# Mixing, projection, second norm and router of a gated layer, worked by pairs of tiles

**Trace summary.** The page is one execution under the profiler, slowest core; times in us unless marked ns, Lnnn a source line. Parts: engine busy times, 40 slices in busy tenths (PEclk is TensorE's granted clock), DMA queues, the critical chain, the costliest instruction groups (busy, mean ns, idle before and its releaser), DMA issues. The chain is left out here.

```text
span 2842.8 us, 37424 instructions
## 1 busy us (share of the span) xinstructions
PE 1651.4 (58%) x12894; PEld 1255.2 (44%) x12894; DVE 1754.3 (62%) x3052; ACT 921.4 (32%) x1810; POOL 876.5 (31%) x765
## 2 busy tenths in 40 slices
PE   4887876001221224699999799999477771005230
PEld 2444444001221224699999677776255551004220
DVE  3999998695000000455655377776899998999026
ACT  1666665001110113233333167776122220003110
POOL 0445455000000000334433233332445540053646
PEclk8888888555555555899999899999555555559675
DMA  2334333311113112644444355552455541003168
GB/s 66 119 115 138 115 127 123 94 31 31 31 31 82 34 31 84 133 86 87 88 88 87 73 124 126 125 126 66 145 178 176 183 150 35 0 9 111 54 159 265
DMA packets 588346, 279.10 MB, mean 98 GB/s; under 512 B 410656, under 2 KB 579392, under 8 KB 587904
## 3 DMA queue, kind: packets, MB, share of 16 engines
q1 hardware_dynamic: 568672, 242.52, 32.5%
q0 software_dynamic: 8416, 21.28, 2.6%
q10 hardware_dynamic: 11072, 12.91, 1.3%
HBM read 175.34 MB, written 101.25 MB: 97 GB/s over the span
## 5 line engine op out<-in xcount | busy, mean ns | idle before, releaser
L675 PE MATMUL pf<-band,vst 94*128 94x64 f32 x512 | 124.2, 424 | 488.1 <-issue 373.5
L675 PEld LDWEIGHTS pf<-band,vst 94*128 94x128 f32 x512 | 114.0, 328 | 498.6 <-issue 493.7
L470 DVE SCALAR_TENSOR_TENSOR acc<-proj,cw,acc 128x512 f32<-128x512 f32 x288 | 275.9, 958 | 43.6 <-ACT acc L401 36.8
L921 DVE MEMSET state<- 128x512 f32 x1 | 0.5, 485 | 470.9 <-PEq L89 470.9
L312 PE MATMUL pP<-hT,wqkv 128*128 128x512 f32 x384 | 220.3, 703 | 75.6 <-ACT acc L401 50.3
L1228 POOL TENSOR_TENSOR sq<-br 128x1024 f32<-128x1024 f32 x64 | 121.2, 1894 | 250.3 <-DMA ht<-hT_d 250.3
L620 POOL MEMSET vwin<- 30x256 f32 x4 | 1.2, 301 | 575.9 <-DMA vwin<-qkv_d 575.9
L990 POOL TENSOR_TENSOR kx<-kqv,rk 128x512 f32<-128x512 f32 x64 | 72.1, 1127 | 331.4 <-DMA tc<-tinv_d 326.6
L642 ACT ACTIVATE fo<-pf 128x256 f32<-128x256 f32 x64 | 24.6, 384 | 390.8 <-PE pf L675 390.8
L1497 POOL TENSOR_TENSOR pr<-br,weight 128x1024 f32<-128x1024 f32 x64 | 123.6, 1933 | 53.1 <-DMA br<-qkv_d 53.0
L312 PEld LDWEIGHTS pP<-hT,wqkv 128*128 128x128 f32 x384 | 75.9, 220 | 142.6 <-issue 56.7
(11 more groups left out here) (232 smaller groups left out, 4943.7 us busy)
## 6 DMA issues: line engine op xcount, KB each, us to landing
qkv_d<-tm SPq DMA_DIRECT2D x64, 512.0 KB, 3.0
br<-qkv_d SPq DMA_DIRECT2D x256, 128.0 KB, 2.5
kqv<-qkv_d SPq DMA_DIRECT2D x256, 96.0 KB, 2.9
br<-fir_d SPq DMA_DIRECT2D x128, 128.0 KB, 2.8
br<-delta_d SPq DMA_DIRECT2D x128, 128.0 KB, 2.7
vwin<-qkv_d SPq DMA_DIRECT2D x32, 376.0 KB
xw<-in_x SPq DMA_DIRECT2D x16, 512.0 KB, 6.0
hT_d<-hT SPq DMA_DIRECT2D x16, 512.0 KB, 4.3
```

The costliest lines, as they stand in the source:

```text
L470: dve.scalar_tensor_tensor(acc[:, m % 2, :], proj[:, m, w0 + tap:w0 + tap + WIN], cw[:, m, tap:tap + 1], acc[:, m % 2, :], ALU.mult, ALU.a ...
L675: mm = pe.matmul(pf[:, par, g * BLK:(g + 1) * BLK], vst[:, par, g, :], band[:, par, g, :], start=True, stop=True)
```

**Timings so far.**

| | before |
|---|---|
| median of 3 runs | 2845.93 us (2845.45 to 2849.93) |
| profiled execution | 2844.71 us, span 2842.8 us |
| granted TensorE clock, mean over the span | 0.727 |
| busy: TensorE, VectorE, ScalarE, GpSimd | 58%, 62%, 32%, 31% |

**Computes.**

```python
    mod = (_silu(L0_c) @ L0_wmod).reshape(L0_c.shape[0], 6, 1, -1)
    sa, ca, ga, sb, cb, gb = (mod[:, 0], ..., mod[:, 5])      # per batch and channel
...
        # end of the attention
        o = sum((w[..., i:i + 1] * branches[i] for i in range(4)))
        o = o * jax.lax.rsqrt((o * o).mean(-1, keepdims=True) + 1e-05) * onorm_w   # by heads of 64
        return o.reshape(b, l, NH * DV) @ Wo
...
    x = x + ga * _L0_attn_ref(h, ...)
    h = _layernorm(x, axis=-1) * (1 + cb) + sb
    x = x + gb * _L0_ffn_ref(h, L0_ffn_gate_w, L0_ffn_experts)
...
        # the ffn: gate logits, Sinkhorn, the top 256 tokens of each of 8 experts, one matrix for each expert
        gate_logits = jnp.einsum('bhnd,hde->bhne', xh, gate_w)
        gates = sinkhorn(gate_logits)
        gv, idx = jax.lax.top_k(g, m)
        routed = xh[bi, hi, routed_indices]
        out = jnp.einsum('bhmei,ehio->bhmeo', routed, experts4) * hard_gates[..., None]
        y = jnp.zeros_like(xh).at[bi, hi, routed_indices].set(out)
```

**Patch.** The mixing stage works by pairs of tiles, 32 of them. The sum over the four branches becomes two additions of contiguous halves. The gate row `ga` is multiplied into four copies of `Wo` at the start, one for each batch; the residual is added straight from PSUM by VectorE, into an `x2` that stays on chip for all tokens. The second norm's scaling and shift run on ScalarE, and its modulation (`cb`, `sb`) moves behind the transpose, where it is a scale and a bias by partition in the copy from PSUM. DRAM gets the unmodulated norm `xn`, the experts gather that and modulate in their own copy (two halves of 128 columns), and the output stage takes `x2` from SBUF. Small additions of an epsilon move into ScalarE's square roots. Buffers have two or three slots of a pair.

```diff
 def modulation(k):
-            for w in range(2):
+            for w, r in enumerate((0, 1, 3, 4)):
...
+                dve.tensor_scalar(sc2T[:, :, w, :], pcol[:, 2 + w, :, :].rearrange("p m b -> p b m"), float(w), None, ALU.add)
...
 def mix_and_route(k):
+    PAIRS = TILES // 2
+        br = k.sb(st, "br6", [P, 3, NBR, 2, C])
+        xt = k.sb(st, "xt", [P, 3, 2, C])
+        pr = k.sb(st, "pr", [P, 2, 2, NBR, C])
+        half = k.sb(st, "halfsum", [P, 2, 2, 2, C])
+        mix = k.sb(st, "mix", [P, 3, 2, C])
...
+        xn = k.sb(st, "xn2", [P, 3, 2, C])
...
         def sync():
-                    sp.dma_start(k.h2_d[t * P:(t + 1) * P, :], h2[:, s, :]).then_inc(h2_out[s].sem, 16)
-                    sp.dma_start(k.x2_d[t * P:(t + 1) * P, :], x2[:, s, :]).then_inc(x2_out[s].sem, 16)
+            for u in range(PAIRS + 5):
+                g, s = u, u % 3
+                if ok(g):
+                    if g >= 3:
+                        sp.wait_ge(*weighed.at(2 * (g - 2)))
+                    for n, src in enumerate((k.qkv_d[3], k.fir_d, k.delta_d, k.qkv_d[2])):
+                        sp.dma_start(br[:, s, n, :, :], tiles(src, g)).then_inc(br_in[s].sem, 16)
+                g, s = u - 2, (u - 2) % 3
+                if ok(g):
+                    if g >= 3:
+                        sp.wait_ge(*x2_ready.at(g - 2))
+                    sp.dma_start(xt[:, s, :, :], tiles(a["x"], g)).then_inc(xt_in[s].sem, 16)
+                g, s = u - 5, (u - 5) % 3
+                if ok(g):
+                    sp.wait_ge(*xn_ready.at(g + 1))
+                    sp.dma_start(tiles(k.xn_d, g), xn[:, s, :, :]).then_inc(xn_out[s].sem, 16)
 
         def tensor():
+            for u in range(PAIRS + 5):
+                # four parts, each with its waits: transposes of on (pair u - 3), of xn (u - 5),
+                # projection with wog[:, g // PPB, j, :] (u - 3), router (u - 5)
...
         def scalar():
+                g, s = u - 3, (u - 3) % 2
+                    act.activation(oT[:, s, :, :], pO[:, s, :, :], ACT.Copy).then_inc(oT_kept.sem)
+                g, s = u - 5, (u - 5) % 2
+                    for j in range(KT):
+                        i = act.activation(h2T[:, s, j, :], pH2[:, s, j, :], ACT.Identity, bias=sc2T[:, b, 0, j:j + 1],
+                                           scale=sc2T[:, b, 1, j:j + 1])
+                g, s = u - 4, u % 2
+                    act.activation(rs[:, s, :, 0], mv[:, s, :, 1], ACT.Sqrt, bias=eps[:, 1:2]).then_inc(rooted2.sem)
+                g, s = u, u % 2
+                    act.activation(msq[:, s, :, :], mix[:, g % 3, :, :], ACT.Square).then_inc(squared.sem)
+                g, s = u - 1, (u - 1) % 3
+                    act.activation(rr[:, s, :, :], rr[:, s, :, :], ACT.Sqrt, bias=eps[:, 0:1], scale=1.0 / D).then_inc(rooted.sem)
+                g, s = u - 4, u % 2
+                    act.wait_ge(*shift.at(g + 1))
...
+                    for t in range(2):
+                        i = act.activation(xn[:, g % 3, t, :], x2[:, 2 * g + t, :], ACT.Identity, bias=rs[:, s, t, 1:2],
+                                           scale=rs[:, s, t, 0:1])
 
         def vector():
-                    dve.tensor_reduce(mix[:, s, :], pr[:, s, :, :].rearrange("p n c -> p c n"), AX, ALU.add).then_inc(mixed.sem)
+            for b in range(B):
+                dve.tensor_tensor(wog[:, b, :, :], wo[:, :, :], rows[:, 0, b, :].unsqueeze(1).broadcast_to([P, KT, C]),
+                                  ALU.mult).then_inc(wo_gated.sem)
+            for u in range(PAIRS + 6):
+                # in this order: gates (pair u - 6), then
+                g, s = u - 4, u % 2
+                    dve.wait_ge(*projected.at(g + 1))
+                    dve.tensor_tensor(x2[:, 2 * g:2 * g + 2, :], pW[:, s, :, :], xt[:, g % 3, :, :], ALU.add).then_inc(x2_ready.sem)
+                # reciprocal rr (u - 2)
+                g, s = u, u % 2
+                    dve.tensor_tensor(half[:, s, :, :, :], pr[:, s, :, 0:2, :], pr[:, s, :, 2:4, :], ALU.add).then_inc(halved.sem)
+                # two bn_stats (u - 4), on = mix * rr (u - 2), two bn_aggr (u - 4)
+                    dve.tensor_tensor(mix[:, g % 3, :, :], half[:, s, :, 0, :], half[:, s, :, 1, :], ALU.add).then_inc(mixed.sem)
+                # reciprocal rs (u - 4), which waits for ScalarE's root; sum of msq by heads (u - 1); shift (u - 4)
 
         def gpsimd():
-                    pool.tensor_tensor(x2[:, s, :], x2[:, s, :], xt[:, s, :], ALU.add).then_inc(x2_ready.sem)
+            for g in range(PAIRS):
+                pool.wait_ge(*br_in[g % 3].at(16 * NBR * (g // 3 + 1)))
+                if g >= 2:
+                    pool.wait_ge(*halved.at(g - 1))
+                # the product pr of each of the two tiles, as before
...
 def experts_and_out(k):
-                dve.wait_ge(*xr_in[s].at(16 * (t // 4 + 1)))
-                dve.tensor_tensor(y[:, s, :], y[:, s, :], xr[:, s, :], ALU.add).then_inc(added.sem)
+                dve.tensor_tensor(y[:, s, :], y[:, s, :], x2[:, t, :], ALU.add).then_inc(added.sem)
...
-                    pool.indirect_dma_start(hg[:, s, :], None, k.h2_d,
+                    pool.indirect_dma_start(hg[:, s, :], None, k.xn_d,
...
-                        act.activation(hgT[:, s, :], pT8[:, s % 2, 0:C], ACT.Copy).then_inc(hgT_kept.sem)
+                        b = (u - 3) // NE
+                        for j in range(KT):
+                            i = act.activation(hgT[:, s, j * P:(j + 1) * P], pT8[:, s % 2, j * P:(j + 1) * P], ACT.Identity,
+                                               bias=sc2T[:, b, 0, j:j + 1], scale=sc2T[:, b, 1, j:j + 1])
+                        i.then_inc(hgT_kept.sem)
...
-                sp.dma_start(xr[:, s, :], k.x2_d[t * P:(t + 1) * P, :]).then_inc(xr_in[s].sem, 16)
```

More of the change, by code:

```diff
@@ L97, in modulation @@
     new = k.sig.new
-    ident, ones, blockdiag, causal, parity, rows, scT = k.ident, k.ones, k.blockdiag, k.causal, k.parity, k.rows, k.scT
+    ident, ones, blockdiag, causal, parity, rows, scT, sc2T = k.ident, k.ones, k.blockdiag, k.causal, k.parity, k.rows, k.scT, k.sc2T
     with ExitStack() as st:
@@ L151, in tensor @@
             pe.wait_ge(*silu.at(1))
-            for w in range(2):
+            for w, r in enumerate((0, 1, 3, 4)):
                 for m in range(KT):
                     for j in range(KT):
-                        i = pe.matmul(pcol[:, w, m, :], wmod[:, j, w * C + m * P:w * C + (m + 1) * P], cs[:, j, :],
+                        i = pe.matmul(pcol[:, w, m, :], wmod[:, j, r * C + m * P:r * C + (m + 1) * P], cs[:, j, :],
                                       start=(j == 0), stop=(j == KT - 1))
@@ L1288, in mix_and_route @@
     new = k.sig.new
-    ident, weight, onorm, gates, rows = k.ident, k.weight, k.onorm, k.gates, k.rows
+    ident, weight, onorm, gates, rows, x2, sc2T = k.ident, k.weight, k.onorm, k.gates, k.rows, k.x2, k.sc2T
+    PAIRS = TILES // 2
+    PPB = PAIRS // B
     with ExitStack() as st:
         wo = k.sb(st, "wo", [P, KT, C])
+        wog = k.sb(st, "wog", [P, B, KT, C])
         gw = k.sb(st, "gw", [P, KT, NE])
[L1293 to L1308, removed]
-        pg = k.ps(st, "pg", [P, 2, 512])
[L1310 to L1323, removed]
@@ new lines, in mix_and_route @@
+        eps = k.sb(st, "eps", [P, 2])
+        br = k.sb(st, "br6", [P, 3, NBR, 2, C])
[3 more added lines that the diff above has]
+        mix = k.sb(st, "mix", [P, 3, 2, C])
+        msq = k.sb(st, "msq", [P, 2, 2, C])
+        rr = k.sb(st, "rr", [P, 3, 2, H])
+        on = k.sb(st, "on", [P, 2, 2, C])
+        oT = k.sb(st, "oT", [P, 2, KT, 2 * P])
+        bn = k.sb(st, "bn", [P, 2, 2, 6])
+        mv = k.sb(st, "mv", [P, 2, 2, 2])
@@ new lines, in mix_and_route, with per_slot @@
+        rs = k.sb(st, "rs", [P, 2, 2, 2])
+        xn = k.sb(st, "xn2", [P, 3, 2, C])
+        h2T = k.sb(st, "h2T", [P, 2, KT, 2 * P])
+        pO = k.ps(st, "pO", [P, 2, KT, 2 * P])
+        pW = k.ps(st, "pW", [P, 2, 2, C])
+        pH2 = k.ps(st, "pH2", [P, 2, KT, 2 * P])
+        pg = k.ps(st, "pg", [P, 2, 512])
+        weights, eps_set, wo_scaled, wo_gated = new(32), new(2), new(1), new(B)
+        def per_slot(n, slots):
+            return [new(16 * n * len(range(s, PAIRS, slots))) for s in range(slots)]
@@ new lines, in mix_and_route @@
+        br_in, xt_in, xn_out = per_slot(NBR, 3), per_slot(1, 3), per_slot(1, 3)
+        weighed, halved, mixed, squared, sums = new(2 * PAIRS), new(PAIRS), new(PAIRS), new(PAIRS), new(PAIRS)
+        rooted, inverse, normed = new(PAIRS), new(PAIRS), new(PAIRS)
+        o_up, oT_kept, projected, x2_ready = [new(PAIRS) for _ in range(4)]
+        stats, mean_var, rooted2, inverse2, shift, xn_ready = [new(PAIRS) for _ in range(6)]
+        h2_up, h2T_kept, routed, kept = [new(PAIRS) for _ in range(4)]
@@ L1325, in sync, with ok, tiles @@
+        def ok(g):
+            return 0 <= g < PAIRS
+        def tiles(x, g):
```

(182 more changed lines are left out.)

104 lines of the change are left out of this document (3 added, 101 removed).

**Outcome.** The kernel now needs 1.4% more time.

| | before | after |
|---|---|---|
| median of 4 runs | 2847.93 us (2845.45 to 2850.28) | 2885.62 us (2884.8 to 2889.4) |
| ratio after / before | | 1.0135, 95% interval 1.0118 to 1.0153 |
| span of the profiled execution | 2842.8 us | 2887.3 us |
| granted TensorE clock, mean | 0.727 | 0.723 |

What follows compares the result with a forecast made beforehand. VectorE was taken to set the mixing stage's pace, with TensorE's low clock as the other limit. The terms, 2846 - 105 + 8 - 10 = 2739 us, gave a prediction of 2740 us, range 2708 to 2782.

Steps and rivals of the forecast that it cites:

- 105 us faster in the mixing stage: Mixing stage: about 105 us less, leaning to a TensorE clock between low and high, mostly high; 126 or 75 less at the ends.
- splitting the copy: Expert loop: splitting its ScalarE copy in two adds an estimated 0.25 us for 32 tiles, 8 us more.
- the loop's period at the high clock, 1.97 us: Expert loop: its period is 1.97 us, of which 0.82 us is not matmul.
- only 32 of the 64 tiles: Experts: the split copy's added 0.25 us was counted for 32 tiles, 8 us in all.
- the period from VectorE's and TensorE's work: Mixing stage: VectorE sets about 6.4 us a pair if TensorE gets the high clock, TensorE 8.0 us at the low.
- VectorE's 5.8 us a pair: Mixing stage: VectorE's new work for a pair, 1.23 + 2.77 + 0.86 + 0.96 = 5.8 us on paper.
- TensorE's granted clock in the mixing stage: Mixing stage: TensorE, then nearly unbroken, was expected between the low clock (0.52 granted) and the high, mostly high.
- The output stage: Last stage: one of three equal DMA streams, the residual's reload, goes; GpSimd's gathers bound it next; 10 us less.
- 0.52 ns a column: Mixing stage: VectorE's cost by column, taken from two rows, with 0.16 us an instruction.
- 0.43 us for 256 columns: Mixing stage: estimate for each of VectorE's two statistics of a pair, from the costs by column and instruction.
- The strongest way to be slower: Mixing stage: engines run one after another with two or three buffers, 12 us a pair, time near 2895 us; slower 0.03.

**Why the prediction was wrong.**

The kernel was forecast at 2740 us, 105 us faster in the mixing stage; it took 2885.62 us, 38 us more than before.

**The main cause is the experts' copy from PSUM.** The change made it two copies of 128 columns with a scale and a bias, because the experts now modulate what they gather. Put alone into the kernel before, these two copies took it from 2848 to 2928 us; the changed kernel with one plain copy took 2806 us. So the edit costs 80 us, more than the whole difference, and without it the change would have been faster by 1.6% (ratio 0.9843).

**How the copy costs that much.** The forecast put splitting the copy at "an estimated 0.25 us for 32 tiles, 8 us more", with no row of the trace behind the 0.25 us; measured, the term is 80 us. Three things in that step failed.

- The size. Two copies take 0.81 us where one took 0.38, 0.43 us more a tile, since a half with its two operands takes 453 ns and the whole took 377 ns. The Trainium skill (ScalarE: Activation LUTs, What ACT_TABLE_LOAD costs) says that an activation has a fixed part beside 0.833 ns a column, and that each scale or bias operand by partition adds about 93 ns. The trace agrees in kind: an estimate from these figures, the fixed part 186 ns, gives 399 ns and 479 ns; measured were 377 and 453.
- The clock. The forecast took the loop's period at the high clock, 1.97 us, as given. The copy lies in a ring of TensorE and ScalarE: expert product, copy of the product (at the low clock the next transposes end about as late), copy of the next input, next product. Before, TensorE began the loop at its lower level, 2.08 us for four matmuls, with one tile every 2.8 to 3.0 us, and rose to a granted 1.00, 1.15 us for four and 1.97 us a tile. With the two copies a tile took 3.40 us, TensorE stood still for 0.90 us of each, and the granted clock stayed at 0.50 through both halves. With a spare matmul in that gap, and both copies left in, the clock came to 1.00, the loop to 2.39 us and the kernel to 2822 us. So the clock costs about 64 us and the copies themselves 16 us. The Trainium skill (TensorE: Matmul & The Clock Gate, Part 1) has it that "the default state is throttled, and activity releases the throttle"; these runs agree, with 0.50 where TensorE stood still for 0.90 of 3.40 us and 1.00 with the spare matmul in that gap.
- The place. The forecast let only 32 of the 64 tiles pay, the second half of the experts; before, the first half ended under the top-k search. At 3.40 us a tile the first half no longer ended under the top-k search, and the second started 38 us later, counted from the start of that search.

TensorE's busy share did not tell any of this: in the expert loop it was 73% (14.62 of 20 us, granted 0.50) in the changed kernel, and 67% (13.49 of 20 us, granted 1.00) before.

**The mixing stage gained 36 us, not 105.** Two steps failed.

- The forecast took the period from VectorE's and TensorE's work and did not follow the load queue. One queue of SyncE loads the branches and stores the norm, in program order, and the store of one pair's norm stands before the load of the pair six behind it. That norm is ready only when VectorE has finished the step in which it sums the pair two ahead of that load, so the load started late, and GpSimd waited 136 of 250 us for the branches (3.3 us before the change). With loads of the residual and stores moved two steps later in that queue, and nothing else, the stage took 258 us instead of 305 and the kernel 2843 instead of 2886 us.
- VectorE's 5.8 us a pair were priced from a product in Sinkhorn, 692 ns for 512 columns, where GpSimd does nothing. With the queue mended a pair took 7.57 us with VectorE busy all the time: the norm's product took 1985 ns and the second half sum 2263 ns, each beside one of GpSimd's products of 2164 ns. With GpSimd's product cut to an eighth both took 0.72 us and a pair 4.8 us, so the 2.8 us that these two lost are the whole difference between 4.8 and 7.57 us. The sum itself was sound: there the thirteen instructions add up to 5.7 us, and a pair takes less because each starts some 0.07 us before the recorded end of the one ahead. The Trainium skill (SBUF — State Buffer, SBUF: two separate sides) says that GpSimd and an instruction of VectorE with two SBUF inputs take turns at a shared pair of ports, the later one standing still until the other is done. The trace agrees: with the queue mended each of the two ended 0.55 us after a product did, and the product that began behind one of them took 2.38 us instead of 1.93.

**What held.** TensorE's granted clock in the mixing stage did rise in part, from 0.52 to 0.67, and the strided sum of 1921 ns a tile is gone. The output stage was forecast at 10 us less and came to 5 less: its DMA load fell from 82% to 62%, and GpSimd's 64 gathers, started 1.30 us apart on average (1.38 before), then set the pace, as the forecast said. The forecast's 0.52 ns a column is a slip: its two rows, 1225 ns for 1024 columns and 692 for 512, give 1.04 ns, and its 0.43 us for 256 columns was worked out with that. The strongest way to be slower was seen as engines running one after another in the mixing stage, 12 us a pair; a pair took 8.9 us, and the loss came from elsewhere. That its 2895 us lie near the measured 2886 is chance.

With both edits, the queue's order and the plain copy, the kernel took 2764 us: the two losses are independent, and 2886 - 43 - 80 = 2763. That is still 24 us above the forecast, and 22 of them lie in the mixing stage, which gained 83 us and not 105: VectorE's turns with GpSimd. The plain copy leaves out the experts' modulation, so this is an account of the losses and not a kernel to use. The spare matmul keeps the modulation, but it was not run together with the queue's other order.

**What to carry to other kernels.**

Look for every ring of engines that a change lengthens, also in stages that it touches with one line: if TensorE is in the ring, price it at both levels of its clock, as the start of the loop in the trace shows them. Follow the in-order load queue step by step as if it were an engine: a store that waits for a late result stops all loads behind it. Price an instruction with two SBUF inputs from a row where the neighbours that it will have are at work.

**What the runs showed of the hardware.**

- More work made the kernel faster: one unread matmul for each expert tile, 0.60 us at the high clock, brought 64 us.
- VectorE's instruction with two inputs in SBUF, 512 columns, took 0.66 us where GpSimd stood still and 2.26 us beside its product, in the same stage of the same run. The turn is taken with whole instructions: with the queue mended each such instruction ended 0.55 us after the end of a product. After the change, two such pieces in one run:

```profile
2155.18 2.26 DVE L1505 TENSOR_TENSOR mix<-halfsum 128x512 f32<-128x512 f32 x1
...
2161.37 0.66 DVE L1505 TENSOR_TENSOR mix<-halfsum 128x512 f32<-128x512 f32 x1
```

- GpSimd's product suffered less: 2164 ns on average beside those instructions, 1932 ns before.
- VectorE's statistics over 256 columns, with one input, took 0.40 us beside a product, as without one. The addition with one input from PSUM lay beside a product only four times in the changed kernel, and took 0.67 to 0.68 us there, as on average (678 ns); one of them, and the product that ran from before its start to after its end:

```profile
2039.44 0.67 DVE L1466 TENSOR_TENSOR x<-pW,xt 128x512 f32<-128x512 f32 x1
```

```profile
2038.33 2.37 POOL L1529 TENSOR_TENSOR pr<-br,weight 128x1024 f32<-128x1024 f32 x1
```

- One input alone is no safe sign. In the kernel before, a VectorE instruction of 4 columns that reads one tile and two constants took 684 ns on average in the mixing stage, 44 us in all. It took 0.15 us where GpSimd stood still, and beside a product up to 1.74 us, ending when the product did. The change happened to remove it; why it waits, where the statistics do not, no run here shows. Its group, a slow one and a quick one, and the product beside the slow one:

```profile
L1482 DVE TENSOR_SCALAR rr<-rr 128x4 f32<-128x4 f32 x64 | 43.8, 684 | 0.0
...
2112.56 1.74 DVE L1482 TENSOR_SCALAR rr<-rr 128x4 f32<-128x4 f32 x1
...
2018.94 0.15 DVE L1482 TENSOR_SCALAR rr<-rr 128x4 f32<-128x4 f32 x1
```

```profile
2112.34 1.93 POOL L1497 TENSOR_TENSOR pr<-br,weight 128x1024 f32<-128x1024 f32 x1 [1.05 <-DMA br<-qkv_d]
```
